# First half of a Newton step moved from VectorE to GpSimd, with all sequences rewritten

**Profile.** One profiled execution on the slowest core, in us unless ns is written; L12 is line 12 of the kernel. 1 busy time (PEld: TensorE's weight loads), 2 busy tenths in 40 slices (PEclk: granted clock), 3 DMA queues, 4 the chain that ended last, 5 costly groups with the idle time before them and its releaser, 6 DMA issues.

```text
span 145.8 us, 4773 instructions
## 1 busy us (share of the span) xinstructions
PE 131.6 (90%) x1737; PEld 92.3 (63%) x1737; DVE 129.0 (88%) x424; ACT 113.4 (78%) x313; POOL 99.0 (68%) x211
## 2 busy tenths in 40 slices
PE   6999999999997999999999999987999979998450
PEld 1965456566583575776585885865878867776220
DVE  0136999999997999999999899999999999999972
ACT  3225466649978698888999998799899999999850
POOL 0001228535967547787979789889889999999761
PEclk9999999999999999999999999999999999999997
DMA  4999671762758451071164289757984320511222
GB/s 140 274 302 261 249 211 40 191 213 42 243 49 197 125 143 21 22 179 39 25 153 119 53 201 220 174 147 236 236 123 112 40 54 18 148 40 36 78 75 72
DMA packets 24712, 19.33 MB, mean 133 GB/s; under 512 B 13168, under 2 KB 20208, under 8 KB 24688
## 3 DMA queue, kind: packets, MB, share of 16 engines
q1 hardware_dynamic: 24400, 18.76, 49.5%
q10 hardware_dynamic: 288, 0.26, 0.5%
HBM read 14.16 MB, written 2.10 MB: 112 GB/s over the span
## 4 chain that ended last, share of the span: by engine, by line
PE 52%; DVE 24%; ACT 8%; DMA 5%; SPq 4%; issue 4%; POOL 1%; POOLq 0%
PE banks L809 17%; DVE x L2107 9%; PE banks L829 7%; PE banks L856 7%; ACT probs L1478 4%; PE banks L815 4%; PE banks L863 4%; DMA xT_s<-xT 3%; PE banks L846 3%; PE banks L839 3%; DMA x1T_b<-x_b 2%; PE banks L821 2%; PE banks L870 2%; DVE att L2117 2%; DVE x L2093 2%
## 5 line engine op out<-in xcount | busy, mean ns | idle before, releaser
L388 POOL TENSOR_SCALAR_AFFINE_SELECT probs<-probs 128x512 f32<-128x512 f32 x64 | 40.8, 657 | 6.2 <-ACT probs L1478 5.9
L2107 DVE TENSOR_REDUCE x<-banks 128x4 f32<-128x512 f32 x64 | 41.5, 680 | 1.1 <-PE banks L839 1.1
L1478 ACT ACTIVATE probs<-banks 128x512 f32<-128x512 f32 x64 | 33.8, 602 | 1.5 <-PE banks L856 1.3
L377 POOL TENSOR_TENSOR rstd<-ve,power 128x1 f32<-128x1 f32 x48 | 27.8, 590 | 10.1 <-DVE ve L2079 9.9
L809 PE MATMUL banks<-w_in,xT_s 128*128 128x512 f32 x60 | 28.6, 601 | 0.4 <-DMA xT_s<-xT 0.4
L1496 ACT ACTIVATE dev<-r,total 128x256 f32<-128x256 f32 x48 | 24.4, 513 | 2.1 <-DVE r L2067 0.7
L856 PE MATMUL banks<-x1T,keys 32*128 32x128 f32 x512 | 18.8, 283 | 1.9 <-DVE x L2107 0.8
L856 PEld LDWEIGHTS banks<-x1T,keys 32*128 32x128 f32 x512 | 15.8, 186 | 6.1 <-DVE x L2107 2.1
L863 PE MATMUL banks<-probs,vals 128*32 128x128 f32 x512 | 17.5, 276 | 0.0
L829 PE MATMUL banks<-w_out,yT_s 128*128 128x256 f32 x64 | 17.0, 388 | 0.0
L809 PEld LDWEIGHTS banks<-w_in,xT_s 128*128 128x128 f32 x60 | 10.7, 190 | 9.8 <-issue 7.7
(11 more groups left out here) (79 smaller groups left out, 242.8 us busy)
## 6 DMA issues: line engine op xcount, KB each, us to landing
vals<-ctxV SPq DMA_DIRECT2D x16, 256.0 KB, 3.9
keys<-ctxK SPq DMA_DIRECT2D x16, 256.0 KB, 3.3
xT_s<-xT SPq DMA_DIRECT2D x16, 128.0 KB, 3.2
x_s<-x SPq DMA_DIRECT2D x16, 128.0 KB, 3.3
out<-res SPq DMA_DIRECT2D x16, 128.0 KB, 1.8
fw_s<-ffn_wT SPq DMA_DIRECT2D x1, 256.0 KB, 4.3
fv_s<-ffn_vT SPq DMA_DIRECT2D x1, 256.0 KB, 4.6
woT_s<-w_oT SPq DMA_DIRECT2D x1, 256.0 KB, 4.6
```

The source lines that it names most:

```text
L377: nc.gpsimd.tensor_tensor(rstd[i][n % RING][:], ve[i][n % RING][:], power[:], ALU.pow).then_inc(rstd_done[i], 1)
L388: nc.gpsimd.affine_select(out=part, in_=part, compare_op=ALU.is_ge, fill=0.0, base=0, pattern=[[0, GH], [1, TOK]], channel_multiplier=-1). ...
L1478: nc.scalar.activation(probs[n % RING][:, c, :, :].rearrange("p g q -> p (g q)"), p[SCORES[n][c]][:], ACT.Exp, scale=HD ** -0.5).then_inc( ...
L2107: nc.vector.tensor_reduce(x1[n % X1R][:, c::GH, HD], p[APPROX[n][c]][:].rearrange("p (h k) -> p h k", h=GH), AX.X, ALU.max, negate=True).t ...
```

**Old kernel.**

| what | value |
|---|---|
| median of three runs | 146.95 us |
| the profiled execution: its own time | 147.53 us |
| span of its trace | 145.8 us |
| PE busy | 131.6 us (90%) |
| DVE (VectorE) busy | 129.0 us (88%) |
| ACT (ScalarE) busy | 113.4 us (78%) |
| POOL (GpSimd) busy | 99.0 us (68%) |
| granted TensorE clock, mean | 0.994 |

**Task.**

```python
q  = (x @ W_q.T).reshape(B, S, H, hd);  kv = (x @ W_kv.T).reshape(B, S, H, hd)
qf, kvf = fft(q, axis=-1), fft(kv, axis=-1)
qf  = qf  / sqrt(sum(|qf|**2))          # unit vectors, per token and head
kvf = cumsum(kvf / sqrt(sum(|kvf|**2)), axis=1)
values = ifft(qf * kvf).real.reshape(B, S, D)
out = values @ W_o.T
...
x = layernorm(x + out)                  # then cross-attention, then feed-forward
```

**Change tried.**

`half_step` computed -0.5 * nA * ssq in one VectorE instruction. It becomes nA * ssq, a plain product on GpSimd. `refine_norms` stays on VectorE and adds -3 where it added 1.5, so that its result is -2 times what it was; both unit vectors carry that factor, their product carries 4, and the inverse transform's table is divided by 4 on the host. All five sequences of calls and the bank lists are written anew. Beside the 16 half steps, one `normalise_x1` goes from ScalarE to VectorE, one `result` goes the other way, and one transpose of `xq` goes from a DMA to TensorE.

```diff
 # GpSimd
+            def half_step(n):
+                nc.gpsimd.tensor_tensor(hA[n % RING][:], nA[n % RING][:], ssq[n % RING][:], ALU.mult).then_inc(half_done, 1)
...
             const_pairs(0)
+            pool.wait_ge(rsA_squared, 1)
+            half_step(0)
+            pool.wait_ge(rsA_squared, 2)
+            half_step(1)
             pool.wait_ge(straight, 1)
             y_real(0)
+            pool.wait_ge(rsA_squared, 3)
+            half_step(2)
...
 # VectorE
-            def half_step(n):
-                nc.vector.scalar_tensor_tensor(out=hA[n % RING][:], in0=nA[n % RING][:], scalar=-0.5, in1=ssq[n % RING][:], op0=ALU.mult,
-                                               op1=ALU.mult).then_inc(half_done, 1)
             def refine_norms(n):
-                nc.vector.scalar_tensor_tensor(out=rnA[n % RING][:], in0=hA[n % RING][:], scalar=1.5, in1=rsA[n % RING][:], op0=ALU.add,
+                nc.vector.scalar_tensor_tensor(out=rnA[n % RING][:], in0=hA[n % RING][:], scalar=-3.0, in1=rsA[n % RING][:], op0=ALU.add,
                                                op1=ALU.mult).then_inc(rnA_done, 1)
...
-            dve.wait_ge(rsA_squared, 1)
-            half_step(0)
             dve.wait_ge(half_done, 1)
...
 # first loads
             sp.dma_start(wq_s[1][:], w_q[1]).then_inc(in_q[1], 16)
+            sp.dma_start(fv_s[:], ffn_vT).then_inc(in_fv, 16)
             sp.dma_start(idftT_s[:], idftT).then_inc(in_idft, 16)
+            sp.dma_start(pairs_s[:], pairs).then_inc(in_pairs, 16)
+            load_xT(1)
+            load_xT(2)
+            sp.dma_start(upto_s[:], upto).then_inc(in_upto, 16)
+            load_x(3)
+            sp.dma_start(woT_s[:], w_oT).then_inc(in_wo, 16)
...
-            load_x(2)
-            load_xT(1)
-            sp.dma_start(fw_s[:], ffn_wT).then_inc(in_fw, 16)
-            sp.dma_start(fv_s[:], ffn_vT).then_inc(in_fv, 16)
-            sp.dma_start(upto_s[:], upto).then_inc(in_upto, 16)
-            sp.dma_start(woT_s[:], w_oT).then_inc(in_wo, 16)
-            load_xT(3)
-            load_xT(4)
-            load_x(3)
-            load_xT(2)
...
 # tables on the host
-                inv[h, :, h, half, k] = row * gain
+                inv[h, :, h, half, k] = row * gain / 4
```

More of the change, by code:

```diff
@@ L198, in _ @@
+            sp.dma_start(woT_s[:], w_oT).then_inc(in_wo, 16)
+            load_xT(4)
+            load_xT(3)
+            load_keys(2)
+            sp.dma_start(fw_s[:], ffn_wT).then_inc(in_fw, 16)
+            load_vals(5)
+            load_keys(0)
+            load_xT(5)
+            load_x(2)
+            load_vals(2)
+            sp.dma_start(ident_s[:], ident).then_inc(in_ident, 16)
+            load_x(0)
+            load_vals(3)
             sp.wait_ge(proj, 2)
             load_xT(7)
-            load_vals(0)
@@ L201, in _ @@
[L201 to L206, removed]
+            load_x(1)
+            load_xT(6)
+            load_keys(5)
+            sp.wait_ge(proj, 3)
+            load_xT(8)
+            load_vals(1)
+            sp.wait_ge(x1_b_done, 1)
+            transpose_x1_b(0)
+            load_x(5)
+            load_vals(0)
+            load_keys(1)
+            load_x(6)
+            load_keys(3)
@@ L207, in _ @@
             load_xT(9)
+            load_vals(4)
+            load_x(4)
             load_keys(4)
[L209 to L221, removed]
+            load_xT(11)
+            sp.wait_ge(x1_b_done, 2)
@@ L235, in _ @@
-            load_vals(3)
-            sp.wait_ge(pv_done[1], 1)
-            load_vals(6)
             sp.wait_ge(scored, 2)
             load_keys(7)
+            load_xT(12)
+            sp.wait_ge(pv_done[2], 2)
+            load_vals(7)
+            load_x(7)
             sp.wait_ge(x1_b_done, 4)
             transpose_x1_b(4)
-            load_xT(15)
-            load_xT(13)
-            load_xT(12)
+            sp.wait_ge(scored, 3)
+            load_keys(8)
+            load_x(8)
+            load_xT(14)
@@ L250, in _ @@
             transpose_xq(1)
-            load_vals(7)
-            load_x(9)
-            load_x(11)
+            load_xT(13)
+            load_vals(6)
+            load_xT(15)
+            load_x(13)
+            sp.wait_ge(added[0], 9)
+            load_x(14)
             sp.wait_ge(x1_b_done, 6)
             transpose_x1_b(6)
-            sp.wait_ge(out_ready_dve, 1)
-            store(0)
             sp.wait_ge(xq_done, 3)
             transpose_xq(2)
-            load_keys(9)
+            load_x(11)
@@ L289, in _ @@
-            transpose_xq(5)
+            sp.wait_ge(pv_done[2], 7)
+            load_vals(12)
             load_x(15)
-            load_vals(10)
-            load_keys(12)
+            load_vals(11)
             sp.wait_ge(x1_b_done, 11)
             transpose_x1_b(11)
[L295 to L298, removed]
+            sp.wait_ge(out_ready_dve, 1)
             store(3)
+            sp.wait_ge(out_ready, 4)
+            store(4)
@@ L322, in _ @@
             transpose_xq(8)
[L323 to L326, removed]
+            load_vals(13)
+            sp.wait_ge(out_ready, 6)
             store(7)
             store(6)
-            sp.wait_ge(out_ready_dve, 4)
[L330 to L336, removed]
+            sp.wait_ge(xq_done, 11)
+            transpose_xq(10)
+            load_vals(15)
+            sp.wait_ge(out_ready_dve, 3)
+            store(8)
+            sp.wait_ge(out_ready, 7)
+            store(9)
+            sp.wait_ge(out_ready, 8)
+            store(10)
+            sp.wait_ge(out_ready, 9)
+            store(11)
+            sp.wait_ge(out_ready_dve, 4)
+            store(12)
             sp.wait_ge(out_ready_dve, 5)
-            store(12)
+            store(13)
             sp.wait_ge(out_ready_dve, 6)
-            store(13)
+            store(14)
             sp.wait_ge(out_ready_dve, 7)
-            store(14)
-            sp.wait_ge(out_ready_dve, 8)
             store(15)
@@ L520, in _ @@
             root(0, 2)
-            pool.wait_ge(added[1], 3)
-            negative_mean(2, 1)
-            pool.wait_ge(y_cos, 11)
+            negative_mean(0, 2)
+            pool.wait_ge(rsA_squared, 13)
+            half_step(12)
+            pool.wait_ge(ve_done[0], 8)
+            root(7, 0)
             y_imaginary(10)
@@ L526, in _ @@
             root(2, 1)
-            root(8, 0)
-            root(7, 0)
-            pool.wait_ge(exps[1], 5)
-            mask(4, 1)
-            negative_mean(1, 2)
-            pool.wait_ge(ve_done[2], 2)
+            negative_mean(1, 2)
+            negative_mean(2, 1)
+            pool.wait_ge(exps[0], 5)
+            mask(4, 0)
+            pool.wait_ge(ve_done[0], 9)
+            root(8, 0)
+            pool.wait_ge(exps[2], 5)
+            mask(4, 2)
             root(1, 2)
+            negative_mean(8, 0)
+            y_real(11)
+            pool.wait_ge(exps[3], 5)
+            mask(4, 3)
             pool.wait_ge(added[1], 4)
             negative_mean(3, 1)
-            pool.wait_ge(exps[0], 5)
-            mask(4, 0)
-            negative_mean(8, 0)
-            mask(4, 3)
-            pool.wait_ge(exps[2], 5)
-            mask(4, 2)
-            y_real(11)
+            mask(4, 1)
+            pool.wait_ge(ve_done[1], 4)
+            root(3, 1)
+            pool.wait_ge(rsA_squared, 14)
+            half_step(13)
             pool.wait_ge(y_cos, 12)
             y_imaginary(11)
-            pool.wait_ge(ve_done[1], 4)
-            root(3, 1)
             negative_mean(9, 0)
-            root(9, 0)
-            pool.wait_ge(exps[3], 6)
-            mask(5, 3)
             pool.wait_ge(x2_done, 4)
             ternary_above(3)
+            pool.wait_ge(exps[0], 6)
+            mask(5, 0)
+            pool.wait_ge(ve_done[0], 10)
+            root(9, 0)
+            mask(5, 2)
             pool.wait_ge(added[1], 5)
@@ L577, in _ @@
             y_real(13)
+            pool.wait_ge(rsA_squared, 16)
+            half_step(15)
+            pool.wait_ge(y_cos, 13)
+            y_imaginary(12)
+            pool.wait_ge(added[1], 6)
+            negative_mean(5, 1)
+            pool.wait_ge(exps[1], 7)
+            mask(6, 1)
+            pool.wait_ge(ve_done[1], 6)
+            root(5, 1)
             pool.wait_ge(y_cos, 14)
-            pool.wait_ge(crossed, 14)
             y_imaginary(13)
-            negative_mean(5, 1)
             pool.wait_ge(added[0], 12)
             negative_mean(11, 0)
-            pool.wait_ge(ve_done[1], 6)
-            root(5, 1)
-            negative_mean(3, 2)
-            pool.wait_ge(exps[0], 8)
-            mask(7, 0)
+            mask(6, 3)
+            pool.wait_ge(exps[2], 7)
             mask(6, 2)
@@ L625, in _ @@
-            y_real(15)
+            pool.wait_ge(crossed, 16)
             pool.wait_ge(y_cos, 16)
-            pool.wait_ge(crossed, 16)
             y_imaginary(15)
-            negative_mean(7, 1)
-            pool.wait_ge(exps[1], 10)
-            mask(9, 1)
+            root(6, 1)
```

(186 more changed lines are left out.)

1372 lines of the change are left out of this document (645 added, 727 removed).

**Estimate beforehand.** VectorE's sum of work was taken to bound the kernel from about 20 us on: 146.95 us, less 2.8 us of half steps, plus 1.0 us given back for the hand-over, made 145.1 us, range 142.9 to 147.2 us.

**Outcome.** Run time went down by 1.2%.

The changed kernel takes 145.6 us (median; 147.34 us for the kernel before beside it): a ratio of 0.9876, 95% interval 0.9834 to 0.9918. Timed once more in a later series it gave a ratio of 0.9949, interval 0.9915 to 0.9983. A few executions of either kernel fall in a second, slower state (one of the first four of the changed kernel, 149.3 us), and the ratios leave these out.

What follows compares the result with a forecast made beforehand.

Steps and rivals of the forecast that it cites:

- the longer way over GpSimd: Norms' chain from ScalarE to GpSimd and back to VectorE, behind longer instructions: about 1 us of the 2.8 given back.
- VectorE's sum of work sets the end; 2.8 us come off: VectorE from about 20 us on: its work sets the end; 16 half steps of 182 ns, 2.8 us, leave it.
- TensorE bounds the early part, and the 2.8 us buy nothing there: Early part: waiting half steps leave TensorE idle, some 0.1 us per element, 148.5 us; slower by over 1% given 0.14.
- The first loads count nothing, either way: First loads: element 2's input comes earlier, element 1's behind another weight; nothing counted for either.
- New sequences may lose or gain as much again: Rewritten sequences of calls: may lose or gain as much as the extra hand-over costs, about 1 us.
- GpSimd's product was sized right: 16 products of 128x32 on GpSimd: about 300 ns each, between 241 and 441 ns, 5 us in all, hidden.

**Why the prediction came true, and for which reason.**

The forecast was 145.1 us, from 2.8 us less of VectorE's work and 1.0 us given back for the longer way over GpSimd; 145.6 us was measured, inside the range of 142.9 to 147.2 us, and faster by 1.2%. In a later series the gain was 0.5%. The time came out, by luck; the reasoning did not: the sum of work on VectorE was not what set the end, and the part of the change that was counted as nothing, the order of the first loads, carried 1.3 of the 1.9 us by which the trace of the changed kernel got shorter, thanks to an early start that not every execution has.

**The main cause: TensorE no longer waits for the input of batch element 2, so that an early start is kept.** The chain of work that ended last, followed back from the end through what each step waited for, shows it when it is listed in order of time. Before the change the chain runs over the queue that issues the loads (SPq) and over the load of element 2's input (`xT_s`), and reaches TensorE at 11.41 us:

```profile
6.43 0.43 SPq L161
6.91 4.46 DMA xT_s<-xT
11.41 1.98 PE banks L809 x4
```

After it, with that load earlier in the queue, the chain is on TensorE from 3.78 us:

```profile
0.79 2.95 DMA first_s<-kv_dft
3.78 3.10 PE banks L786 x16
```

The span of the profiled execution fell by 1.9 us, from 145.8 to 143.9 us, in three parts. Between the starts of the first whole projection (elements 1 and 2, 512 columns each) lie 0.72 us (9.17 to 8.45 us). From there to the projection of elements 4 and 3, 0.63 us (14.53 - 9.17 = 5.36 us against 13.18 - 8.45 = 4.73 us), because element 2's input arrives in time instead of holding TensorE till 11.41 us. The rest, from there to the end, is 0.55 us shorter (131.27 against 130.72 us; 131.00 us with the half steps put back on VectorE).

The 0.72 us are not the change's doing. Ahead of the projections TensorE folds the weights with the transform's table, and eight of these matmuls took 421 ns each in the profiled execution before and 275 ns in the changed one; both durations came with either order of the loads. At the same duration the new beginning starts no earlier: 9.49 us against 9.17 us in the old one at 421 ns, 8.45 us against 8.10 us at 275 ns. What the new load order does is to let a start count. With the old loads the projection of elements 4 and 3 began at 14.53 us after slow folds and at 14.47 us after quick ones; in the changed kernel at 14.22 and 13.18 us. So the load order was worth 0.3 us in one case and 1.3 us in the other, one trace each.

The timed runs do not settle this split. With the new beginning alone (element 2's input early, two folds exchanged) in the old kernel the ratio was 0.9986, with an interval of 0.9956 to 1.0016. And a changed kernel without the fold of the output weights, so with less work, took 0.9998 where the changed kernel took 0.9949; differences of that size between two ratios need more runs.

- **"VectorE's sum of work sets the end; 2.8 us come off": wrong.** The 16 half steps lie where the chain does not run over VectorE. Before the change it is on TensorE from 11.41 to 83.2 us, but for 1 us, and nearly all of VectorE's share of it (24% of the span) comes later, while the half steps begin between 11.5 and 83.4 us:

```profile
L2029 DVE SCALAR_TENSOR_TENSOR hA<-nA,ssq x16: 129/183/218, 11.5 to 83.4; 128x32 f32<-128x32 f32 x16
```

  That the chain runs over TensorE early and over VectorE late was said in the prediction, from shares that do not show an order; the list bears it out, and it speaks against this step. With the 16 half steps put back on VectorE in the changed kernel, the ratio was 0.9979 against the 0.9949 of a later series, 0.3% or 0.4 us, and the stretch from the first whole projection to the end 135.73 us against 135.45 and 135.51 us. In the old sequences, too, the half steps were worth 0.3% (0.9986 with the new beginning alone, 0.9957 with both). The intervals overlap, so 0.3% is what both pairs show and not a settled figure. A busy share of 10 of 10 us did not mean that each microsecond removed comes off the end.
- **What became of the rest of the 2.8 us.** VectorE's busy time fell by 0.9 us only, since the new sequences gave it two copies of 0.42 us and small operations took longer. And the hand-over, for which 1 us was given back in all, cost VectorE 1.5 us at two waits for GpSimd, 1.15 us of it at the first half step. The group of `refine_norms` in the changed kernel:

```profile
L2048 DVE SCALAR_TENSOR_TENSOR rnA<-hA,rsA 128x32 f32<-128x32 f32 x16 | 3.1, 194 | 1.5 <-POOL hA L379 1.5
```

  This idle time was 0.1 us before, with 0.8 us ahead of the half steps.
- **"TensorE bounds the early part, and the 2.8 us buy nothing there": the rival was right on the place and half right on the price.** VectorE's work counts there, but at a discount: with 2.8 us less of cross products the time fell by 0.6%, 0.9 us (the stretch by 1.0 to 1.1 us). TensorE's work alone did not count: without the 0.86 us of folding the output weights nothing was gained, and TensorE waited 0.24 us for VectorE instead. Each engine's slack is the other's wait: with the half steps put back, the chain ran over VectorE for 16 of the 20 us from 25 to 45 us, where it was on TensorE throughout in the changed kernel.
- **"The first loads count nothing, either way": the step that failed most.** In the kernel before, the input of element 2 was the load that the chain ran over. With it loaded early (and two folds exchanged) in the old kernel, the profiled execution, the fastest of ten, took 144.2 us, nearly the changed kernel's 143.9 us. The timed ratio is much smaller, 0.9986, as what the early load gains depends on when TensorE is ready for it. In the old order the projection of element 2 began at 11.41 us where TensorE was ready late, and at 11.35 us where it was ready early (first whole projection at 8.10 us): an early start was thrown away. In the new order it is kept.
- **"New sequences may lose or gain as much again": they did neither, within the intervals.** The old sequences with the early load, the exchanged folds and the half steps on GpSimd, the first of them ahead of a late copy, took a ratio of 0.9957, the changed kernel 0.9949.
- **GpSimd's product was sized right:** 295 ns in the mean, 300 ns estimated, 4.7 us in all. But for the two waits named above, VectorE did not wait for it.

Not all of the early gain reached the end. The last projection began at 78.46 us before and at 75.86 us after, 2.60 us earlier, of which 1.9 us are left; in this last part the chain now runs over GpSimd as well (13% of the span, 1% before). What took the 0.7 us was not tested.

**Why the first series showed 1.2% and the second 0.5%.** In part it is the kernel before, whose median was 147.34 us of 4 in the first and 146.95 us of 26 in the second, 0.3% apart. For the rest the start is the likely reason, though only two executions of the changed kernel were traced. In the first series the profiled execution ended at 143.9 us and the two others compared at 143.8 and 143.5 us; in the second the profiled one ended at 145.0 us and the others compared between 143.4 and 145.5 us. The main difference found between the two traces is the start, 8.45 and 9.49 us, which the eight folding matmuls of 275 and 421 ns made for the greater part; from there both took 135.5 us. Against the kernel before (145.8 us) the changed kernel's traces end 0.8 us earlier after slow folds and 1.9 us after quick ones, an estimate of 0.5% and 1.3% for the two cases. What makes the folds slow or quick is not shown.

How the gain splits between the early load and the exchange of the folds was not measured apart.

**What to carry to other kernels.**

Where two engines are both full, don't subtract work: read the first microseconds of the timeline on the engine that carries the early chain, since a wait there is kept to the end (here, in two executions of one program, 1.04 us of start gave 1.1 us of end). Compare such starts between executions of one kernel first: 0.72 us of the difference seen here came with the execution and not with the change. Look next where the moved work lies: half steps that begin between 11.5 and 83.4 us take little off a chain that runs over TensorE till 83.2 us. Look also where a moved instruction will stand in its new engine's sequence: with the first half step behind a copy that waits for a late load, VectorE idled 2.23 us (1.15 us in the changed kernel), and the gain was gone (a ratio of 1.0029, against 0.9957 with the half step ahead of the copy). And time a change of half a per cent in more than one series, beside its rivals.

**What the runs showed of the hardware.**

- The same 128x128 float32 matmuls at 6 to 7 us took 275 ns in one execution and 421 ns in another of one program, and their weight loads 192 and 333 ns, although five warming matmuls ran from 1.24 us to about 3.55 us in both. The column of the granted clock read 1.00, its upper level (2.4 GHz), in both. The windows of 5 to 10 us, of the changed kernel, first execution and once more:

```profile
5.00:10.00 5.00, 5.00 (x25) 4.01 (x24) 1.54 (x3) 1.37 (x3) 0.40 (x1) 1.00 1.01 275
```

```profile
5.00:10.00 5.00, 5.00 (x23) 4.52 (x23) 0.85 (x2) 1.08 (x3) 0.40 (x1) 1.00 0.93 258
```

  The Trainium skill, page "TensorE: Matmul & The Clock Gate", section "Part 1: The HAM clock gate (the "warmup" mystery)", has two levels of the clock, 1.2 GHz for an idle and 2.4 GHz for a busy array, and says that the moment of the rise differs between executions of one kernel. A start that differs fits that, but the durations differ by a factor of 1.5 (weight loads 1.7) and not by 2; that it is the clock and nothing else, no row here shows.
- A product of 128x32 on GpSimd took 253 ns in the median, and 295 ns in the mean with one of 707 ns; on VectorE the half step took 182 ns.
- The Trainium skill, page "Perfetto Trace Analysis", section "Identifying the Most-Contended Engine", counts the occupancy of VectorE as a fair measure of how near it is to its limit. VectorE was busy 121.5 of the 125 us from 15 to 140 us in the changed kernel, near its limit by that measure; of 2.8 us of cross products taken from it there, a third (0.9 us) came off the end.
